# First projection: VectorE writes each scaled head once and GpSimd makes its second copy

**Trace summary.** One profiled execution on the slowest core, in us unless ns is written; L12 is line 12 of the kernel. 1 busy time (PEld: TensorE's weight loads), 2 busy tenths in 40 slices (PEclk: granted clock), 3 DMA queues, 4 the chain that ended last, 5 costly groups with the idle time before them and its releaser, 6 DMA issues.

```text
span 875.4 us, 13801 instructions
## 1 busy us (share of the span) xinstructions
PE 802.4 (92%) x4270; PEld 612.4 (70%) x4271; DVE 546.3 (62%) x1173; ACT 366.9 (42%) x1175; POOL 373.1 (43%) x396
## 2 busy tenths in 40 slices
PE   6888799999999899989999999999998799999995
PEld 4555445555555555548888878888886689999994
DVE  4958765777677756675998667777766433333331
ACT  4457133544354332344444366776660032222220
POOL 7256553344447364345475044444442312222221
PEclk9999599989899988999999999999998799999998
DMA  8580000000000000003600093000001364555520
GB/s 303 170 307 35 1 0 1 1 1 0 1 1 1 0 1 1 0 1 111 255 1 0 1 301 104 12 19 13 14 12 61 101 266 176 182 180 176 174 80 3
DMA packets 31887, 67.14 MB, mean 77 GB/s; under 512 B 3103, under 2 KB 22909, under 8 KB 30813
## 3 DMA queue, kind: packets, MB, share of 16 engines
q1 hardware_dynamic: 28699, 56.17, 18.3%
q0 software_dynamic: 2560, 10.17, 3.6%
q10 hardware_dynamic: 578, 0.19, 0.1%
HBM read 54.74 MB, written 12.68 MB: 77 GB/s over the span
## 4 chain that ended last, share of the span: by engine, by line
PE 67%; DVE 17%; issue 6%; ACT 3%; POOL 3%; DMA 2%; DVEq 0%; SPq 0%; ACTq 0%; POOLq 0%
PE PS L2105 9%; PE PS L2093 9%; PE PS L1488 7%; PE PS L734 6%; PE PS L1468 6%; PE PS L1296 5%; PE PS L1274 3%; PE PS L725 3%; PE PS L771 3%; PE PS L701 3%; PE PS L726 2%; DVE row_best L846 2%; PE PS L743 2%; POOL rrms L551 2%; ACT pc L1670 1%
## 5 line engine op out<-in xcount | busy, mean ns | idle before, releaser
L1055 ACT ACTIVATE EX<-PS 128x512 f32<-128x512 f32 x144 | 78.9, 594 | 133.4 <-PE PS L726 130.6
L846 DVE TENSOR_REDUCE row_best<-PS 128x1 f32<-128x1024 f32 x64 | 77.8, 1221 | 41.8 <-PE PS L701 41.5
L1015 POOL TENSOR_TENSOR sumP<-sumP,EX 128x1024 f32<-128x1024 f32 x32 | 75.7, 2364 | 43.1 <-ACT EX L1055 42.7
L1670 ACT ACTIVATE pc<-PS,mx 128x77 f32<-128x77 f32 x256 | 78.8, 359 | 26.8 <-DVE mx L1565 26.8
L2093 PEld LDWEIGHTS PS<-xeT,w 128*128 128x128 f32 x736 | 85.6, 192 | 3.6 <-DMA w<-in_L_ffn_W 1.3
L2093 PE MATMUL PS<-xeT,w 128*128 128x128 f32 x736 | 86.1, 275 | 2.0 <-DMA w<-in_L_ffn_W 1.1
L2105 PE MATMUL PS<-w,heT 128*128 x368 | 83.3, 379 | 1.3 <-DVE oe L2035 1.3
L2132 POOL DMA_INDIRECT out<-oe,target x23 | 23.2, 1011 | 126.1 <-DVE oe L2035 126.1
L734 PE MATMUL PS<-EX,V 128*64 128x512 f32 (+1 forms) x288 | 76.5, 640 | 0.0
L2105 PEld LDWEIGHTS PS<-w,heT 128*128 128x128 f32 x368 | 68.1, 190 | 10.0 <-issue 1.7
L1488 PE MATMUL PS<-vw,pcT 128*128 128x256 f32 (+1 forms) x320 | 73.0, 383 | 1.2 <-ACT pcT L1683 1.2
(11 more groups left out here) (283 smaller groups left out, 1716.1 us busy)
## 6 DMA issues: line engine op xcount, KB each, us to landing
w<-in_L_ffn_W SPq DMA_DIRECT2D x31, 1024.0 KB, 10.1
vw_rows<-vwn SPq DMA_DIRECT2D x2, 1232.0 KB
kwH_rows<-kwH SPq DMA_DIRECT2D x1, 2464.0 KB, 7.4
kwL_rows<-kwL SPq DMA_DIRECT2D x1, 2464.0 KB, 13.7
kwH<-kwH_rows POOLq DMA_DIRECT2D x1, 2464.0 KB, 12.3
kwL<-kwL_rows POOLq DMA_DIRECT2D x1, 2464.0 KB, 19.2
vw<-vw_rows SPq DMA_DIRECT2D x2, 1152.0 KB, 13.3
XR<-in_x SPq DMA_DIRECT2D x4, 512.0 KB, 13.4
```

The lines of the kernel that those rows point to most:

```text
L846: dve.tensor_reduce(row_best[:, n % 2, t // GT, t % GT:t % GT + 1], PSf[:, 512 * at:512 * at + S], AX.X, ALU.max, negate=True).then_inc(ma ...
L1015: pool.tensor_tensor(sumP[:], before, EX[:, (KT * n + c) % EB, :, :], ALU.add).then_inc(pool_summed, 1)
L1055: act.activation(EX[0:r, k % EB, i, :], PS[0:r, ST_AT + i, :], ACT.Exp).then_inc(exp_done, 1)
L1670: last = act.activation(pc[:, p, h * C:h * C + C], PS[:, 1 + part, (h - h0) * C:(h - h0) * C + C], ACT.Exp, bias=mx1[:, p, h:h + 1], accum ...
```

**Old kernel.**

- time, median of 3 runs: 876.07 us (872.5, 876.07, 883.99)
- the profiled execution: span: 875.4 us (it has no separate time on record)
- PE busy: 802.4 us, 92%
- DVE busy: 546.3 us, 62%
- ACT busy: 366.9 us, 42%
- POOL busy: 373.1 us, 43%
- stretch 48 to 92 us (the nine items): PE, DVE, ACT, POOL busy: 36.2, 31.4, 26.3, 22.8 us of 44
- granted TensorE clock in that stretch; whole span: 0.93; 0.950

**Computes.**

```python
xn = layernorm(x, ln_x_g, ln_x_b)
ln = layernorm(latents, ln_l_g, ln_l_b)
q = ln @ W_q
kv = jnp.concatenate([xn @ W_kv, ln @ W_kv], axis=1)
k, v = (kv[..., :INNER], kv[..., INNER:])
to_heads = lambda t: t.reshape(t.shape[0], t.shape[1], HEADS, DIM_HEAD).transpose(0, 2, 1, 3)
q, k, v = (to_heads(q), to_heads(k), to_heads(v))
qn = rmsnorm(q, q_gamma) * SCALE     # t / max(norm(t) / sqrt(64), eps) * gamma, for each head
kn = rmsnorm(k, k_gamma)
sim = jnp.einsum('bhid,bhjd->bhij', qn, kn)
```

**Change tried.** VectorE's scaling writes only the first of the two copies of a head (512 values of a row in place of 1024). GpSimd copies it into the second place, after its `KA` copy of item i-2, and TensorE's transposes wait for that copy (`qk2_twin`). TensorE's reuse of the PSUM bank still waits for VectorE alone (`qk2_ready`). A semaphore that nothing used (`rl_ready`) is gone.

```diff
@@ dve_project
-                dve.tensor_tensor(qk2[:, p, :, :, :], rows.unsqueeze(2).to_broadcast([P, h, 2, E0]),
-                                  rrms[:, p, :].unsqueeze(2).unsqueeze(3).to_broadcast([P, h, 2, E0]), ALU.mult) \
+                dve.tensor_tensor(qk2[:, p, :, 0, :], rows, rrms[:, p, :].unsqueeze(2).to_broadcast([P, h, E0]), ALU.mult) \
                    .then_inc(qk2_ready, 1)
@@ pool_project
                 pool.wait_ge(high_ready, keys_of(b, j))
                 pool.tensor_copy(KA[0:E0, :, j * P:j * P + w], KB[0:E0, :, j * P:j * P + w].bitcast(F32)).then_inc(keys_ready, 1)
+            if i < ITEMS:
+                pool.wait_ge(qk2_ready, b * ITEMS + i + 1)
+                pool.tensor_copy(qk2[:, p, :, 1, :], qk2[:, p, :, 0, :]).then_inc(qk2_twin, 1)
@@ turn_heads in pe_project
-            pe.wait_ge(qk2_ready, item(i) + 1)
+            pe.wait_ge(qk2_twin, item(i) + 1)
```

More of the change, by code:

```diff
@@ L330, in layers_kernel @@
     (g_zT_low, stats_ready, rstd_ready, pool_own, root_in, root_out, z_ready, zT_done, lnT_ready, qkv_done, v_done, v_ready, sq_ready,
-     ssum_ready, rms_mean, rrms_ready, qk2_ready, qkT_done, high_ready, low_ready, keys_ready, bias_added) = sems(
+     ssum_ready, rms_mean, rrms_ready, qk2_ready, qk2_twin, qkT_done, high_ready, low_ready, keys_ready, bias_added) = sems(
          "g_zT_low stats_ready rstd_ready pool_own root_in root_out z_ready zT_done lnT_ready qkv_done v_done v_ready sq_ready "
-         "ssum_ready rms_mean rrms_ready qk2_ready qkT_done high_ready low_ready keys_ready bias_added")
+         "ssum_ready rms_mean rrms_ready qk2_ready qk2_twin qkT_done high_ready low_ready keys_ready bias_added")
     (ctx_done, shift_in, rows_set, s_done, max_ready, shift_done, wq_ready, st_done, exp_done, pv_done, pool_summed,
-     dve_summed, sum_done, rl_ready, ot_ready, proj_done, proj_added) = sems(
+     dve_summed, sum_done, ot_ready, proj_done, proj_added) = sems(
          "ctx_done shift_in rows_set s_done max_ready shift_done wq_ready st_done exp_done pv_done pool_summed "
-         "dve_summed sum_done rl_ready ot_ready proj_done proj_added")
+         "dve_summed sum_done ot_ready proj_done proj_added")
     (fold_done, fold_read, fold_high, wfc_split) = sems(
```

**Predicted.** The VectorE-GpSimd loop set the first projection's pace, with TensorE only 0.08 us under it. Five items at 0.54 us plus four at 0.08 us gave 3.0 us: 876.07 - 3.0 = 873.1 us, range 868.0 to 879.0.

**Effect.** The kernel needs nearly the same time, 0.45% less.

| | before | after |
|---|---|---|
| time, median of 20 runs each | 880.7 us | 876.09 us |
| ratio after to before, 95% interval | | 0.9955 [0.9933, 0.9977] |
| profiled execution: time; span | no time; 875.4 us | 875.12 us; 873.2 us |
| first power to first row-score product | 38.69 us | 36.18 us |
| DVE busy; POOL busy | 546.3; 373.1 us | 542.9; 379.5 us |

The kernel is faster by 4.0 us (880.7 x 0.0045), with 2.0 to 5.9 us in the interval; at the 2% level it is no change. Of the 31 runs of the kernel before that the experiments share, one took 3607.83 us and is left out of every number. The row "first power to first row-score product" is the length of the changed stage, read from the starts of the first `rrms` and of the first `PS<-KA,QA` product in each trace. It is 2.51 us shorter.

The account below looks back on a forecast made before the run.

Parts of the forecast that it names:

- The main cause: First projection, VectorE-GpSimd loop: scaling halved to 0.68 us, loop 0.54 us shorter, 3.77 to 3.23 us an item.
- The copy was taken as hidden: GpSimd's copy of 512 columns, about 0.60 us, runs during VectorE's next sums; GpSimd free about when the next power can start.
- TensorE wanting the copy more than an item later: First projection: TensorE needs GpSimd's copied heads more than one item later, supporting the claim that the copy is hidden.
- The case in which the change makes the kernel slower: GpSimd's strided copy takes some 2.4 us, not 0.6: loop about 4.8 us, 1.0 us more per item, 885 us.
- TensorE's floor: First projection: products and values 2.58 us plus transposes 1.11 us, 3.69 us an item; four middle items gain only 0.08 us each.
- The last items: First projection: last two items, like the first three, gain the full 0.54 us each, as TensorE has run ahead.
- let the 3.0 us through one to one: After the first projection: attention starts 3.0 us earlier, the rest keeps its length, so the kernel ends 3.0 us earlier.

**Why the prediction was right, and where a term was off.**

The forecast was 873.1 us, 3.0 us faster than the 876.07 us that the kernel before had in three runs, no change at the 2% level. Over 20 runs each the kernel before took 880.7 us and the changed one 876.09 us. The measured gain is 4.0 us, with 2.0 to 5.9 in the interval, and by the traces the changed stage (from GpSimd's first power to the first product of the attention's row scores) is 2.51 us shorter, 36.18 for 38.69 us. The mechanism was right; that the size fits so well is in part luck, as two of its terms were off in opposite directions.

**The main cause, as forecast.** In each of the nine items VectorE sums squares, GpSimd takes the power, VectorE scales, and only then sums the next item. That loop set the pace before, at 3.77 us an item, and the chain of waits ran through it. The change makes VectorE write each scaled head once, and GpSimd copies it to its second place. Halving the elements of the scaling took it from 1.225 to 0.692 us (0.68 forecast) and the loop from 3.77 to 3.24 us (3.23 forecast). With the long scaling put back, and GpSimd's copy kept, the pace returned to 3.77 us and the stage to 38.97 us, against 38.69 us before the change and 36.18 us after it. With three more scaling passes in the changed kernel, 1.8 us an item, the pace rose to 5.03 us. So the shorter scaling is the cause of the shorter stage.

**The copy was taken as hidden, and is, but only just.** It takes 0.61 us in most items (0.60 forecast), and GpSimd is idle for 0.20 us before the next power. Leaving out seven of the nine copies gained nothing (stage 36.46 us); a second copy in each item made the pace 3.70 us and the stage 38.22 us, which puts what was free at 0.10 us an item. The forecast had TensorE wanting the copy more than an item later. It wants it sooner, for item 2 at 66.81 us, 1.8 us after the copy's end at 64.99 us, and for item 1 0.9 us after, but never has to wait for it. The case in which the change makes the kernel slower needed a copy of 2.4 us, and did not occur. A price not foreseen is 0.29 us, once: the first copy runs beside VectorE's four normalisations, which then took 1.67 us in place of 1.38 us. This is why the first interval between powers fell by 0.23 us and not by 0.54 us; with the long scaling put back beside the copy that interval was 0.29 us longer than before the change.

**TensorE's floor was mis-sized.** It was put at 3.69 us an item, so that the four middle items would give 0.08 us each, beside five items at the full 0.54 us. In the trace after the change TensorE runs end to end at 3.46 us an item: 1.72 for products, 0.86 for values, 0.87 for eight transposes. I had taken 1.11 us for the transposes from a row of the timeline before; that is the time from the first start to the modelled end of the last, and the next products start before that end. Start to start they take 0.87 us. The rows also hid why TensorE looked full before: in the middle items its transposes fell into two fours with a wait for VectorE's low parts between them, and it was 1.19 us from their start to the next product (70.46 to 71.65 us). With 3.46 us in its place the forecast's own sum would have been 5 x 0.54 + 4 x 0.31 = 3.9 us. The Trainium skill, "Trainium Kernel Development and Optimization", section "Performance Expectations", calls matmul busy time a bad metric for how close a kernel is to roofline, because matmuls are pipelined. This case agrees: TensorE read busy for 3.70 of the 3.77 us of that item before, and yet an item went to 3.46 us.

**The last items did not give the full 0.54 us.** I had counted the first three and the last two items at the full gain, as TensorE had run ahead. By the starts of the powers four intervals out of eight gave 0.52 to 0.54 us and three 0.23, 0.35 and 0.43 us, but item 7 to 8 became 0.20 us longer (3.98 for 3.78 us), and the stretch from the last power to the first row-score product gave back 0.41 us (7.29 for 6.88 us). There the scaling no longer waits for the power. On VectorE, from the timeline of the kernel after the change (start us, us, what, idle before):

```profile
79.62 0.74 DVE L487 SCALAR_TENSOR_TENSOR QB<-PS,cols,QB 64x512 fp32r<-64x512 f32 x1 [0.93 <-ACT QA L537]
80.40 0.76 DVE L492 SCALAR_TENSOR_TENSOR KB<-PS,cols,KB 64x512 fp32r<-64x512 f32 x1
81.19 0.69 DVE L499 TENSOR_TENSOR qk<-PS,rrms 128x512 f32<-128x512 f32 x1
```

and on GpSimd:

```profile
78.78 1.64 POOL L550 TENSOR_TENSOR rrms<-rms,minus_half 128x8 f32<-128x8 f32 x1 [0.20 <-DVE rms L480]
```

The power was there at 80.42 us, and the scaling began at 81.19 us, because the low parts stand before it in VectorE's program and had waited 0.93 us for ScalarE. ScalarE came late to its high parts since TensorE, now the limit, began the transposes only at 77.39 us, and since ScalarE scaled the context rows first (77.65 to 78.45 us). The floor that was too high and the tail that was too generous nearly cancel: 2.92 us by the powers less 0.41 us, 2.51 us for 3.0 us forecast.

**From the stage to the end.** The forecast let the 3.0 us through one to one. In the two profiles the stage gave 2.5 us, the attention was 1.7 us longer (324.08 for 322.40 us) and the rest 1.9 us shorter (458.97 for 460.85 us). The instructions of both are the same, and the granted clock read 0.91 for 0.92 and 0.98 for 0.97, so I take these two for the clock's scatter. Over all runs that have a clock on record the time falls by 7.8 us for each 0.01 of mean granted clock (a straight line with one slope for the six kernels, 90 runs). Read off at a clock of 0.945 it is:

| kernel | us at clock 0.945 | less before | stage less before |
|---|---|---|---|
| before | 878.7 | | |
| the change | 876.9 | -1.8 | -2.51 |
| both places written by VectorE, GpSimd's copy kept | 879.1 | +0.4 | +0.28 |
| no copy from item 2 on | 876.2 | -2.5 | -2.23 |
| copy twice | 877.8 | -0.8 | -0.47 |
| three more passes | 885.8 | +7.1 | +11.63 |

with a standard error of about 0.5 us on each difference. The changed kernel and the one with the long scaling put back are 2.2 us apart, with a standard error of 0.6 us, which the medians and their intervals could not show. The small shifts of the stage come through to the end within that error; of the large one 4.5 us do not, and what absorbs them stays open. The 1.8 us at equal clock lie just below the 2.0 to 5.9 us that the 20 runs each gave; they rest on 30 other runs of the kernel before, as the first 20 have no clock on record. Two standard errors around 1.8 us reach from 0.9 to 2.7 us, and the stage's 2.5 us are in both.

**What to carry to other kernels.**

When a loop between two engines sets the pace, shorten the pass that lies in it, and put the work taken from it where the other engine already waits; then measure that gap, since no more than it is free (0.20 us idle here, of which 0.10 us was usable, and a second copy cost nearly the whole gain). Before counting on n times the saving, find the next limit by start-to-start times, not by busy times, and look at the last items apart: once the loop is faster, what stands between its steps in program order (here the low parts that wait for ScalarE) takes over.

**What the runs showed of the hardware.**

A GpSimd copy of 128x512 float32 beside VectorE's four normalisations from SBUF to SBUF slowed both. Four normalisations of 128x256 took 1.38 us alone, 1.66 to 1.67 us beside one copy and 1.96 us beside two, and the copy took 0.73 us in place of 0.61 us. The delay falls on single instructions: alone each of the four took 0.40 to 0.41 us, beside one copy three took 0.40 us and the second of them 0.70 us, and beside two copies two took 0.70 us. The single normalisation of the context rows, which began 0.15 us before its copy (70.90 and 71.05 us), kept its 0.41 us, and only the copy took 0.73 us. Of the kernel after:

```profile
56.16 1.67 DVE L466 TENSOR_SCALAR Z<-XR,meanvar,rstd 128x256 f32<-128x256 f32 x4
```

```profile
56.30 0.73 POOL L558 COPY qk<-qk 128x512 f32<-128x512 f32 x1 [0.79 <-DVE qk L499]
```

and of the kernel with two copies:

```profile
55.95 1.96 DVE L467 TENSOR_SCALAR Z<-XR,meanvar,rstd 128x256 f32<-128x256 f32 x4
```

Beside the sums of squares, which read SBUF once, neither was slower: 0.68 and 0.61 us. The Trainium skill, "SBUF — State Buffer", section "SBUF: two separate sides", says that VectorE in a 2-port mode and GpSimd share one port pair, which one of them holds for a whole instruction. The trace agrees in so far as a normalisation and a copy held each other up, one instruction at a time. What the wait cost was measured: 0.29 us on VectorE for each copy beside the four normalisations, less than half of the copy's 0.61 us. In which mode the normalisations ran no row shows.
